# Five of 64 feed-forward banks rectified and split by VectorE alone, in a two-layer transformer kernel

**Profile.** How to read it: one execution, slowest core, us unless ns; L and a number is a source line. 1 busy time by engine, 2 the same in 40 slices (tenths; PEclk the granted TensorE clock), 3 DMA queues, 4 the chain that set the end, 5 groups by cost and what they waited for, 6 DMA issues and landing times.

```text
span 835.4 us, 17855 instructions
## 1 busy us (share of the span) xinstructions
PE 749.4 (90%) x6751; PEld 245.8 (29%) x6751; DVE 551.5 (66%) x1186; ACT 760.7 (91%) x856; POOL 64.2 (8%) x84
## 2 busy tenths in 40 slices
PE   8878888999989899898998899988997999999996
PEld 6222222332322223232332223222231222323332
DVE  7877884868683687656685666836878376377322
ACT  3989899989999999899999999989996999899985
POOL 4111100000020100101010010101001000000000
PEclk9999999999999999999999999999999999999999
DMA  3917337202535025440365114360253403302500
GB/s 104 182 38 176 77 90 194 73 2 76 140 75 129 14 77 139 103 102 14 115 133 138 33 52 140 82 159 2 102 128 81 122 2 123 81 1 88 128 13 14
DMA packets 45934, 73.99 MB, mean 89 GB/s; under 512 B 7344, under 2 KB 23344, under 8 KB 45712
## 3 DMA queue, kind: packets, MB, share of 16 engines
q1 hardware_dynamic: 44032, 67.21, 31.4%
q0 software_dynamic: 1744, 5.44, 2.1%
q10 hardware_dynamic: 64, 0.10, 0.0%
HBM read 36.84 MB, written 35.65 MB: 87 GB/s over the span
## 4 chain that ended last, share of the span: by engine, by line
PE 47%; ACT 29%; DVE 12%; issue 11%; DVEq 0%; DMA 0%; ACTq 0%; SPq 0%
ACT probs L807 28%; PE ps_pv L981 18%; PE ps_s L962 11%; PE ps_misc L828 6%; PE ps_misc L832 6%; PE ps_misc L833 4%; PE ps_misc L821 1%; ACT ff_out L759 1%; DVE pv_sb L1509 1%; DVE h_lo L1218 0%; ACT ff_out L761 0%; DVE tmp L1276 0%; DVE qk_rest L1269 0%; DVE qk_thirds L1266 0%; DVE xn L1093 0%
## 5 line engine op out<-in xcount | busy, mean ns | idle before, releaser
L807 ACT ACTIVATE probs<-ps_s 128x1024 f32<-128x1024 f32 x768 | 723.5, 1053 | 40.6 <-PE ps_s L962 40.0
L981 PE MATMUL ps_pv<-probs,v_aug 128*32 128x512 f32 x3072 | 411.4, 608 | 14.5 <-DVE pv_sb L1509 7.7
L962 PE MATMUL ps_s<-q_ab,k_ab 32*128 32x512 bf16 x896 | 88.9, 387 | 22.9 <-ACT probs L807 22.1
L962 PE MATMUL ps_s<-q_c,k_c 32*128 32x512 f32 (+1 forms) x640 | 81.0, 495 | 27.3 <-ACT probs L807 26.2
L981 PEld LDWEIGHTS ps_pv<-probs,v_aug 128*32 128x32 f32 x3072 | 61.7, 108 | 106.3 <-issue 79.1
L1216 DVE CAST h_hi<-ff_out 128x512 fp32r<-128x512 f32 x64 | 27.3, 427 | 93.7 <-ACT ff_out L759 91.2
L832 PE MATMUL ps_misc<-h_hi,k_w 128*128 128x512 f32 x192 | 85.9, 447 | 0.4 <-DVE tmp L1276 0.3
L1509 DVE STREAM_TRANSPOSE pv_sb<-ps_pv 128x512 f32<-128x512 f32 x48 | 34.4, 717 | 69.3 <-PE ps_pv L981 67.4
L833 PE MATMUL ps_misc<-h_lo,k_w 128*128 128x512 f32 x192 | 75.7, 395 | 0.0
L962 PEld LDWEIGHTS ps_s<-q_c,k_c 32*128 32x128 f32 (+1 forms) x640 | 30.9, 181 | 136.7 <-ACT probs L807 113.7
L962 PEld LDWEIGHTS ps_s<-q_ab,k_ab 32*128 32x128 bf16 x896 | 22.8, 91 | 158.6 <-ACT probs L807 127.0
(11 more groups left out here) (167 smaller groups left out, 592.1 us busy)
## 6 DMA issues: line engine op xcount, KB each, us to landing
parts_dram<-qk_parts SPq DMA_DIRECT2D x38, 256.0 KB, 3.0
parts_dram<-qk_parts SPq DMA_DIRECT2D x16, 512.0 KB, 2.8
q_c<-parts_dram SPq DMA_DIRECT2D x32, 256.0 KB, 4.9
k_c<-parts_dram SPq DMA_DIRECT2D x32, 256.0 KB, 7.1
thirds_dram<-qk_thirds SPq DMA_DIRECT2D x42, 192.0 KB, 2.7
q_ab<-thirds_dram SPq DMA_DIRECT2D x56, 128.0 KB, 2.9
k_ab<-thirds_dram SPq DMA_DIRECT2D x56, 128.0 KB, 3.3
thirds_dram<-qk_thirds SPq DMA_DIRECT2D x28, 128.0 KB, 2.7
```

The source lines that it names most:

```text
L807: nc.scalar.activation(probs[:, U.slot(s), 2 * half:2 * half + 2], ps_s[:, 2 * pair:2 * pair + 2], ACT.Exp, bias=0.0 if U.first else -SCAL ...
L962: ins = nc.tensor.matmul(ps_s[:, bank, :], k[row:row + n, slot, c * P:(c + 1) * P], q[row:row + n, slot, :], start=True, stop=True)
L981: ins = nc.tensor.matmul(ps_pv[32 * j:32 * j + 32, :], v_aug[:, U.v, c, a:a + 32], probs[:, U.slot(s), j, :], start=c == 0 and not odd, st ...
```

**Timings so far.**

| what | value |
|---|---|
| time, median of 3 runs | 836.71 us (836.52 to 837.96) |
| the profiled execution's own time | 837.15 us |
| its span in the profile | 835.4 us |
| TensorE busy | 749.4 us (90%) |
| ScalarE busy | 760.7 us (91%) |
| VectorE busy | 551.5 us (66%) |
| exponentials L807, ScalarE, 768 | 723.5 us, mean 1053 ns |
| relu L759, ScalarE, 64 | 39.7 us, mean 621 ns |
| high part L1216, VectorE, 64 | 27.3 us, mean 427 ns |
| low part L1218, VectorE, 64 | 44.3 us, mean 693 ns |
| chain that ended last | PE 47%, ACT 29%, DVE 12%, issue 11% |

**Task.**

```python
def _L1_ffn_ref(x, k0, k1, k2, s0, s1, s2):
    def _conn_dense(kernel_bool, x):
        w = jnp.where(kernel_bool, jnp.float32(1.0), jnp.float32(-1.0))
        return x @ w
    h = jnp.concatenate([x, -x], axis=-1)
    h = s0 * _conn_dense(k0, h)        # 128 -> 512
    h = jax.nn.relu(h) * 2
    h = s1 * _conn_dense(k1, h)        # 512 -> 512
    h = jax.nn.relu(h) * 2
    h = s2 * _conn_dense(k2, h)        # 512 -> 128
    return h
...
xn = _layernorm(x, axis=-1)
x = x + _L1_attn_ref(xn, L1_attn_w_qkv, L1_attn_w_proj) + _L1_ffn_ref(xn, ...)
```

**Modification.** For five of the 64 rectified banks, block 0 of `ff0` of sequences two to six (b = 1 to 5), ScalarE makes no relu. VectorE reads the bank twice: it writes max(bank, 0), rounded to fp32r, as the high part, and max(bank, 0) minus the high part as the low part. The bank is handed back to TensorE after the second of the two. The plan counts these five as VectorE's.

```diff
@@ -72,6 +72,8 @@
 PE_ONLY = ("ff1", "ff2")
+
+DIRECT = (("ff0", 1, 0), ("ff0", 2, 0), ("ff0", 3, 0), ("ff0", 4, 0), ("ff0", 5, 0))
@@ -176,6 +178,10 @@
+def taker(item):
+    return "dve" if item in DIRECT else TAKER[item[0]]
+
@@ -191,7 +197,7 @@
             if is_job(item):
-                e = TAKER[item[0]]
+                e = taker(item)
                 n[e] += 1
@@ -1211,6 +1217,16 @@
                 n = 2 * (2 * NF * b + (0 if name == "ff0" else NF) + f)
+                if (name, b, f) in DIRECT:
+                    dve.wait_ge(job_made, PLAN.made[name, b, f])
+                    settled()
+                    nc.vector.tensor_scalar(hi, ps_misc[:], 0.0, None, ALU.max).then_inc(ff_split, 1)
+                    dve.wait_ge(ff_split, n + 1)
+                    nc.vector.scalar_tensor_tensor(lo, ps_misc[:], 0.0, hi.bitcast(F32), ALU.max, ALU.subtract).then_inc(ff_split, 1)
+                    dve.wait_ge(ff_split, n + 2)
+                    dve.sem_inc(job_taken, 1)
+                    last[:] = ff_split, n + 2
+                    return
                 wait_taken(dve, (name, b, f))
                 settled()
                 nc.vector.tensor_copy(hi, ff_out[:]).then_inc(ff_split, 1)
```

**Forecast.** ScalarE and TensorE were taken to bound the kernel in turns, with a third wait ending last at the change. Five places keeping 0.3 to 0.45 us gave 1.5 to 2.2 us: 834.8 us predicted, range 833.6 to 836.5 us.

**Effect.** The edit hardly moved the run time (-0.25%).

The changed kernel takes 834.6 us, the median of 8 runs (833.91 to 836.11), against 836.79 us for the kernel before in the same comparison (836.21 to 837.96). The ratio is 0.9975 with a 95% interval of 0.9966 to 0.9984: 2.2 us faster, 0.25%. The profiled execution took 835.34 us, and its span is 833.6 us (835.4 us before).

The account below looks back on a forecast made before the run.

Parts of the forecast that it names:

- The wait: Before TensorE's pv at 291.39: its 0.74 us idle, labelled exponentials, was read as waiting for VectorE's take, ending at 291.29.
- The cost of the late bank: Two bank reads of 0.69 us each free it at about 289.8; the second block's product starts 0.35 us later.
- The size per place: After the second block's product (0.76 us) and scores (0.33 us), pv starts at 290.95, 0.44 us earlier than 291.39.
- That it stays: ScalarE keeps some 0.3 of 0.48 us, its next scores wait ends 0.4 us sooner; 0.3 to 0.45 us stay per place.
- The sum: Five places at 0.3 to 0.45 us each give 1.5 to 2.2 us, if later waits don't give it back; 834.8 us.
- The other side: Pv didn't wait for the take; the late bank delays scores and exponentials 0.35 us five times: 838.5 us; chance of slower 0.06.

**Why the prediction was right.**

**The main cause.** The kernel is 2.2 us faster because VectorE no longer waits for ScalarE's relu at five places. It so makes the take (it moves the last unit's finished sums out of their bank, and TensorE's first pv of the new unit, its product of probabilities and values, waits for that) 0.66 us sooner (0.49 us at the first place). With the take alone put back to about its old time (0.07 us later than before, 0.25 us at the first place), by one more VectorE operation of 0.69 us ahead of it, and ScalarE still spared, the kernel took 837.94 us beside 837.42 for the kernel before: nothing of the gain was left.

**What the gain needs beside it.** ScalarE's removed relu brings nothing by itself. With the take late, the kernel took 837.94 us without that time and 837.89 us with it. But it lets the gain last: with the take early and a relu of ScalarE's put back in its old turn, TensorE was 0.38 to 0.40 us ahead two blocks on, and then waited for the exponentials until 0.05 to 0.12 us were left of each place, 0.41 us of the change's 2.46; that kernel took 836.56 us beside 837.42. So the two parts don't add. Against the kernel with both put back (837.89 us, 0.5 us over the kernel before, as its take is a little later), the early take alone gives 1.3 us (837.89 less 836.56), ScalarE's time alone nothing, and both some 2.7 us (0.5 and the 2.2 that the change gave in its own comparison).

**The wait was read rightly, against its label.** The prediction said that the pv, which the trace puts down to the exponentials, in truth waits for the take, as it needs only exponentials of two steps ago. Four kernels show it (the one before, the one with the take alone put back late, one that hands the bank back sooner, and the one with both parts put back): with the take's end at 291.29, 292.35, 291.29 and 292.32 us the pv started at 291.39, 292.45, 291.39 and 292.42, always 0.10 us behind, and so at all five places. In the changed kernel the take ended at 290.43 and the pv started only at 290.60, 0.32 us behind the start of the scores ahead of it; there the pv follows the scores, and the idle is gone.

**The cost of the late bank was read rightly.** The prediction gave 0.35 us for the second block, which waits until VectorE has read the bank twice. Measured: 0.31 to 0.32 us at all five places. The two reads took 0.69 us each, as forecast from VectorE's other reads of that bank. The Trainium skill, page "VectorE: DVE Perf Modes", section "Why PSUM operands drop a tier", says that an operand in PSUM keeps 32-bit data at one element a cycle. The trace agrees: the cast of 128x512 took 0.43 us from SBUF, and the rectifying operation with one tensor input 0.69 us from the bank, which lies in PSUM.

**The size per place was too small.** The prediction put the pv 0.44 us earlier, and it was 0.59 at four of the five places (0.42 at the first, where ScalarE had come to its relu 0.15 us sooner than at the others). The mis-sized term is the stretch from the bank's return to the pv. It was taken as 0.35 us late, then 0.76 for the product and 0.33 for the scores; it was 0.31, 0.67 and 0.32. These rows are of the kernel before; the weight load (PEld) of the scores stands idle for 0.46 us and waits for exponentials:

```profile
289.50 0.50 PE L832 MATMUL ps_misc<-h_hi,k_w 128*128 128x512 f32 x1
...
290.25 0.10 PEld L962 LDWEIGHTS ps_s<-q_ab,k_ab 32*128 32x128 bf16 x4 [0.46 <-ACT probs L807]
290.26 0.40 PE L962 MATMUL ps_s<-q_ab,k_ab 32*128 32x512 bf16 x4
```

In the changed kernel the same load stands idle for 0.37 us:

```profile
290.27 0.10 PEld L968 LDWEIGHTS ps_s<-q_ab,k_ab 32*128 32x128 bf16 x4 [0.37 <-issue]
```

So the 0.76 held a short wait of 0.09 us. It goes if TensorE comes later or if ScalarE is sooner: the distance was 0.67 us too with the bank back at its old time and ScalarE spared, and 0.66 us with the bank late and ScalarE's relu put back. This is how small waits hide in a distance between two starts.

**That it stays was right, the reason only in part.** The prediction had ScalarE keep some 0.3 us of its 0.48 and the next wait of 0.30 us for scores end sooner, so that 0.3 to 0.45 us stay per place. ScalarE's exponentials behind the second relu did start 0.33 us sooner, 3.56 us after the first block's last product before and 3.23 us in the changed kernel (one row of each):

```profile
291.41 2.03 ACT L807 ACTIVATE probs<-ps_s 128x1024 f32<-128x1024 f32 x2
```

```profile
290.88 5.85 ACT L813 ACTIVATE probs<-ps_s 128x1024 f32<-128x1024 f32 x6
```

Measured, 0.51 to 0.53 us were left some 20 us on (0.37 at the first): the wait of 0.30 us was gone and ScalarE's next six exponentials ran without a pause. What the prediction did not say is that each half needs the other: it named a saving of TensorE and one of ScalarE side by side, and in the traces neither alone keeps more than 0.12 us per place.

**The sum.** It gave 1.5 to 2.2 us and 834.8 us; 834.6 us was measured. The five places give 2.46 us in the traces, over the top of the forecast, as four of them keep more than the 0.45 us that it allowed at most. That the time came out within 0.2 us of the forecast is in part luck: the executions of one kernel spread over 2 us, and the clock and waits elsewhere in a trace make differences of 1 us.

**The other side.** The prediction's way to a slower kernel was that the pv didn't wait for the take, so that the late bank would cost 0.35 us at each place, 838.5 us. It did not come: the pv started later than before only where the take ended later. With the bank late and the take put back, it was 0.07 us later at four places and 0.24 us at the first, which is the take's own lateness. The late bank cost nothing there, as TensorE's idle ahead of the pv took it up (0.59 us were left of 0.74).

**What to carry to other kernels.**

Where two engines take turns and a third one stands between them, look for the instruction that the third has queued behind the change, not for the work that the change saves: here an in-order engine had a take behind a wait for a busy engine, and the take was what mattered. Test the two effects of a change by putting back one at a time and then both; time saved on an engine that waits just behind it was worth nothing here by itself, and was still what made the other saving last. When the label of a wait names work that must have been done long ago, compare the start with the ends of all that the instruction waits for; a distance that stays the same to 0.01 us in several kernels, while the end itself is moved, points to the real one.

**What the runs showed of the hardware.**

- TensorE's clock fell in one trace and not in five others at the very same wait. After an idle of 1.25 or 1.26 us the next 32 small products took 1.08 us in the kernel before and in the four experiments; in the changed kernel they took 1.77 us, with 0.76 of full speed granted from 446 to 452 us (0.50 from 446 to 448) and 1.13 us lost. In the kernel before, windows of 2 us between 646 and 650 us, after a wait of 4.56 us, had 0.50 granted, the lower of the two levels (1.2 of 2.4 GHz). The Trainium skill, page "TensorE: Matmul & The Clock Gate", section "What's actually happening", says that the clock is set by how busy the engine has been recently; both falls stand behind a wait of TensorE, but five traces have the shorter wait without a fall. A single trace of a change worth 2 us is therefore read place by place, not by its span.
- Handing the bank back by an increment that follows the operation costs VectorE 0.21 us between the low part and the take (0.10 us without the increment, in the kernel before, where the low part ends at 290.47 and the take starts at 290.57), and TensorE starts 0.11 us behind the low part's end.
- ScalarE's relu of 128x512 took 0.65 us from SBUF in the run that put it back, and 0.65 us from the bank 2.3 us later in the same kernel: the place of the input made no difference to it there.
